# Mamba and SwiGLU layer: two of four time blocks weighed on ScalarE and summed in PSUM instead of one

## The edit

Two of the four time blocks of each state (`UPPER`) are weighed by ScalarE and turned back into PSUM, as one was; VectorE adds the other two (`LOWER`). The lower blocks share one PSUM bank, the upper ones another, and the sums of the upper blocks take two banks; `gt` has four buffers, `acc` two time blocks in place of three. The normalising of all chunks but the last is done by GpSimd's `tensor_scalar` instead of ScalarE's activation. Each group of silus is cut in two parts, in successive beats, between the same two table loads. The tables of beats are set anew. The last chunk's tail turns two sums instead of three.

```diff
-FILL_AT = {"xin0": (-1, -1), "xin1": (-1, 0), "xin2": (1, 1), "xin3": (4, 4), "yt0": (4,), "yt1": (6,), "yt2": (7,),
-           "yt3": (7,), "conv0": (8,), "o0": (12, 12, 12, 13), "conv1": (14,), "o1": (17, 17, 17, 17),
-           "o2": (17, 17, 17, 17), "o3": (18, 18, 18, 19), "conv2": (19,), "res0": (21, 21), "conv3": (22,),
-           "res1": (24, 25), "res2": (25, 25), "res3": (26, 26), "x1t0": (31,), "x1t1": (31,), "gate0": (34, 34),
-           "gate1": (34, 35), "gate2": (37, 37), "gate3": (38, 38), "gate4": (38, 38), "gate5": (38, 38),
-           "dtb": (40, 41, 42, 43), "up0": (43, 43), "dt0": (45,), "ct": (46,), "up1": (46, 46), "dt1": (46,),
-           "up2": (48, 49), "dt2": (49,), "up3": (50, 50), "up4": (52, 52), "up5": (52, 52), "dt3": (52,),
-           "down0": (54, 54, 55, 55, 56, 56), "down1": (56, 56, 57, 57, 57, 57), "down2": (58, 58, 58, 58, 58, 59),
-           "down3": (60, 60, 60, 61, 61, 61)}
+FILL_AT = {"xin0": (0, 1), "xin1": (1, 1), "xin2": (2, 3), "yt0": (5,), "yt1": (6,), "xin3": (6, 6), "conv0": (7,),
+           "o0": (13, 13, 13, 15), "conv1": (14,), "o1": (17, 17, 17, 17), "o2": (17, 18, 18, 18), "conv2": (18,),
+           "o3": (19, 19, 19, 20), "res0": (21, 21), "conv3": (21,), "res1": (24, 26), "res2": (26, 26),
+           "res3": (27, 29), "x1t0": (34,), "x1t1": (34,), "gate0": (34, 34), "gate1": (34, 34), "gate2": (36, 37),
+           "gate3": (38, 38), "gate4": (38, 39), "gate5": (40, 40), "dtb": (40, 41, 41, 42), "up0": (43, 45),
+           "dt0": (44,), "up1": (47, 47), "ct": (47,), "dt1": (48,), "up2": (48, 49), "up3": (50, 50), "dt2": (51,),
+           "up4": (51, 51), "up5": (52, 52), "dt3": (52,), "down0": (53, 54, 54, 54, 54, 55),
+           "down1": (55, 56, 56, 56, 56, 57), "down2": (58, 58, 58, 58, 59, 59), "down3": (61, 62, 62, 63, 63, 63)}
...
-FILL_BANKS, HT_BANKS = 2, 2
-REST = 3
-TURN_AT, ADD_AT, WEIGH_AT, BACK_AT = (4, 4, 5, 6), (5, 6, 7), (6,), (9,)
-GT = 3
-READ_AT = {"conv0": 12, "conv1": 18, "conv2": 22, "conv3": 26, "ct": 48, "down0": 57, "down1": 60, "down2": 60,
-           "down3": 62, "dt0": 48, "dt1": 50, "dt2": 52, "dt3": 57, "dtb": 45, "gate0": 37, "gate1": 37, "gate2": 39,
-           "gate3": 40, "gate4": 41, "gate5": 41, "o0": 15, "o1": 18, "o2": 18, "o3": 21, "res0": 25, "res1": 27,
-           "res2": 29, "res3": 29, "up0": 45, "up1": 48, "up2": 50, "up3": 51, "up4": 52, "up5": 52, "x1t0": 32,
-           "x1t1": 33, "xin0": 3, "xin1": 3, "xin2": 5, "xin3": 6, "yt0": 5, "yt1": 6, "yt2": 8, "yt3": 8}
-BEAT = {"gate y": [8, 10, 12, 14], "times u": [54, 55, 59, 61], "x1 low": [33, 33], "mean": [23, 64],
-        "rstd": [24, 64], "shift": [26, 65], "norm": [27, 68], "silu uz": 31, "silu gate": 43,
-        "first skip": [6, 6, 8, 8]}
+FILL_BANKS = 2
+UPPER = LOWER = 2
+TURN_AT, WEIGH_AT, ADD_AT, BACK_AT = (4, 4, 5, 6), (5, 7), (5, 7), (8, 9)
+GT = 4
+READ_AT = {"conv0": 15, "conv1": 18, "conv2": 20, "conv3": 26, "ct": 50, "down0": 56, "down1": 59, "down2": 60,
+           "down3": 63, "dt0": 48, "dt1": 50, "dt2": 52, "dt3": 55, "dtb": 45, "gate0": 36, "gate1": 37, "gate2": 39,
+           "gate3": 40, "gate4": 41, "gate5": 42, "o0": 16, "o1": 18, "o2": 19, "o3": 22, "res0": 24, "res1": 27,
+           "res2": 31, "res3": 32, "up0": 46, "up1": 47, "up2": 50, "up3": 50, "up4": 51, "up5": 53, "x1t0": 34,
+           "x1t1": 34, "xin0": 2, "xin1": 6, "xin2": 6, "xin3": 11, "yt0": 6, "yt1": 7}
+BEAT = {"gate y": [10, 11, 11, 14], "times u": [53, 54, 55, 61], "x1 low": [35, 35], "mean": [23, 65],
+        "rstd": [24, 65], "shift": [27, 67], "norm": [33, 68], "silu uz": 33, "silu gate": 44,
+        "upper skip": [5, 5, 7, 7]}
...
         h = sb("h", [P, 2, DB, T + 1])
         carry = sb("carry", [P, NS, DB])
-        acc = sb("acc", [P, 2, REST, DI])
...
         nmr = sb("nmr", [P, TT])
         da = [bank(f"da{n}") for n in range(2)]
-        ht = [bank(f"ht{n}") for n in range(HT_BANKS)]
-        ht_first = bank("ht_first")
...
                     mm = nc.tensor.transpose(bank[:, m * P:(m + 1) * P], h[:, n % 2, m, t * P:(t + 1) * P], ident[:, :])
                 return mm
-            def turn_first(i, n):
+            def turn_upper(i, n, k):
                 pe.wait_ge(h_ready, i * NH + (n + 1) * DB)
-                after(pe, gt_ready, i * NS + n)
-                turn(ht_first, n, 0).then_inc(first_turned, 1)
-            def turn_rest(i, n, t):
+                after(pe, gt_ready, i * NUP + n * UPPER + k)
+                turn(ht_upper, n, k).then_inc(upper_turned, 1)
+            def turn_lower(i, n, k):
                 pe.wait_ge(h_ready, i * NH + (n + 1) * DB)
-                q = n * REST + t - 1
-                before = q - HT_BANKS
-                if 0 <= before < REST:
-                    pe.wait_ge(acc_begun, i * REST + before + 1)
+                before = n * LOWER + k - 1
+                if 0 <= before < LOWER:
+                    pe.wait_ge(acc_begun, i * LOWER + before + 1)
                 else:
-                    after(pe, acc_done, i * NSUM + (before if before < 0 else before - REST) + 1)
-                turn(ht[q % HT_BANKS], n, t).then_inc(ht_ready, 1)
-            def turn_back(i, n):
-                if n == 0:
-                    after(pe, first_done, i * DB)
-                pe.wait_ge(gt_ready, i * NS + n + 1)
+                    after(pe, acc_done, i * NSUM + max(before - LOWER + 1, 0))
+                turn(ht_lower, n, UPPER + k).then_inc(lower_turned, 1)
+            def turn_back(i, n, k):
+                if n == 0 and k == 0:
+                    after(pe, upper_done, i * DB)
+                pe.wait_ge(gt_ready, i * NUP + n * UPPER + k + 1)
                 for m in range(DB):
-                    mm = nc.tensor.matmul(y_first[:, m * P:(m + 1) * P], lhsT=gt[:, (i * NS + n) % GT, m * P:(m + 1) * P],
-                                          rhs=ident[:, :], is_transpose=True, start=(n == 0 and m == 0),
-                                          stop=(n == NS - 1 and m == DB - 1), skip_group_check=True)
+                    mm = nc.tensor.matmul(y_upper[m // 2][:, (m % 2) * HALF + k * P:(m % 2) * HALF + (k + 1) * P],
+                                          lhsT=gt[:, (n * UPPER + k) % GT, m * P:(m + 1) * P], rhs=ident[:, :],
+                                          is_transpose=True, start=(n == 0 and k == 0 and m % 2 == 0),
+                                          stop=(n == NS - 1 and k == UPPER - 1 and m % 2 == 1),
+                                          skip_group_check=True)
                 mm.then_inc(gt_back, 1)
             def turns(i, beat, first, last):
-                for t, at in enumerate(TURN_AT):
+                for j, at in enumerate(TURN_AT + BACK_AT):
                     due_now = state_due(at, i, beat)
-                    if due_now is not None and in_steps(at, beat, first, last):
-                        if t:
-                            turn_rest(*due_now, t)
-                        else:
-                            turn_first(*due_now)
-                due_now = state_due(BACK_AT[0], i, beat)
-                if due_now is not None and in_steps(BACK_AT[0], beat, first, last):
-                    turn_back(*due_now)
+                    if due_now is None or not in_steps(at, beat, first, last):
+                        continue
+                    c, n = due_now
+                    if j >= len(TURN_AT):
+                        turn_back(c, n, j - len(TURN_AT))
+                    elif j % 2:
+                        turn_lower(c, n, j // 2)
+                    else:
+                        turn_upper(c, n, j // 2)
             pe.wait_ge(win_loaded, 16)
             pe.wait_ge(ident_ready, 1)
...
                         act.wait_ge(softplus_step, done + 2)
                         nc.scalar.activation(d, d, ACT.Ln, bias=1.0).then_inc(softplus_step, 1)
-            def silu_uz(c, par):
-                nc.scalar.preload_act_table_set(SILU_SET)
+            def silu_u(c, par):
                 act.wait_ge(conv_raw, (c + 1) * DB)
                 nc.scalar.activation(u[:, par, :, :], u[:, par, :, :], ACT.Silu).then_inc(u_ready, 1)
+            def silu_z(c, par):
                 act.wait_ge(res_raw, (c + 1) * DB)
                 nc.scalar.activation(z[:, par, :, :], z[:, par, :, :], ACT.Silu).then_inc(z_ready, 1)
-                nc.scalar.preload_act_table_set(EXP_SET)
-            def silu_g(c):
-                nc.scalar.preload_act_table_set(SILU_SET)
-                act.wait_ge(gate_raw, (c + 1) * HB)
-                nc.scalar.activation(kb[:, :, :], kb[:, :, :], ACT.Silu).then_inc(gate_ready, 1)
-                nc.scalar.preload_act_table_set(EXP_SET)
+            def silu_g(c, half):
+                blocks = slice(half * HB // 2, (half + 1) * HB // 2)
+                act.wait_ge(gate_raw, c * HB + (half + 1) * HB // 2)
+                nc.scalar.activation(kb[:, blocks, :], kb[:, blocks, :], ACT.Silu).then_inc(gate_ready, 1)
```

(119 more changed lines are left out.)

42 lines of the change are left out of this document (23 added, 19 removed).

## The computation

```python
x_in, res = split(x @ W_in)                      # 256 -> 2 x 512
x_conv = silu(causal_dw_conv(x_in, conv_w, conv_b))
dt, Bm, Cm = split(x_conv @ W_x, [16, 32])       # 16 states
delta = softplus(dt @ W_dt + b_dt)
A = -exp(A_log)
# per token, for 512 channels x 16 states:
h = exp(delta * A) * h + delta * Bm * x_conv
y = sum_n(h * Cm) + x_conv * D
x = layernorm(x + (y * silu(res)) @ W_out)
h = silu(x @ w_gate.T / 127) * (x @ w_up.T / 127)   # 768 wide
x = layernorm(x + h @ (w_down.T / 127))
```

## Where the time went without the edit

| | |
|---|---|
| median of three runs | 2082.88 us |
| profiled execution, its own time | 2082.83 us |
| span of its records | 2081.0 us |
| granted TensorE clock, mean | 0.925 of full speed |
| busy TensorE (PE), weight loads (PEld) | 1670.7 us, 1198.0 us |
| busy VectorE (DVE) | 1912.1 us |
| busy ScalarE (ACT) | 1526.7 us |
| busy GpSimd (POOL) | 1609.0 us |

### One profiled run, no edit

The page is one execution under the profiler, slowest core; times in us unless marked ns, Lnnn a source line. Parts: engine busy times, 40 slices in busy tenths (PEclk is TensorE's granted clock), DMA queues, the critical chain, the costliest instruction groups (busy, mean ns, idle before and its releaser), DMA issues.

```text
span 2081.0 us, 30251 instructions
## 1 busy us (share of the span) xinstructions
PE 1670.7 (80%) x8880; PEld 1198.0 (58%) x8880; DVE 1912.1 (92%) x2312; ACT 1526.7 (73%) x2578; POOL 1609.0 (77%) x1500
## 2 busy tenths in 40 slices
PE   6667788887888788787888888878787888888768
PEld 2445555655656566565655656556565655656657
DVE  3999998999999999998999999999998999999996
ACT  5665877778687686977778687686877768677664
POOL 2788787887878878787887978778787887978871
PEclk9979999998999989999998999999999998999799
DMA  6303122131222303122141221303213041220100
GB/s 225 128 32 122 42 91 92 32 133 51 100 74 72 112 32 124 60 75 99 39 135 42 91 92 54 130 32 112 72 62 112 32 142 42 92 82 32 61 21 21
DMA packets 82243, 165.98 MB, mean 80 GB/s; under 512 B 9874, under 2 KB 27538, under 8 KB 82083
## 3 DMA queue, kind: packets, MB, share of 16 engines
q1 hardware_dynamic: 82082, 164.05, 23.0%
HBM read 88.00 MB, written 8.91 MB: 47 GB/s over the span
## 4 chain that ended last, share of the span: by engine, by line
POOL 25%; PE 24%; DVE 18%; ACT 17%; issue 13%; DVEq 1%; DMA 1%; SPq 0%; POOLq 0%; ACTq 0%
POOL dbu L1029 16%; DVE h L1187 13%; PE fill L481 6%; PE fill L555 5%; PE ht L612 5%; DVE acc L1200 3%; POOL delta L277 3%; POOL du L279 3%; ACT da L923 3%; ACT kb L842 3%; PE fill L504 2%; POOL kb L1019 2%; PE fill L535 2%; PE ht_first L612 1%; ACT z L816 1%
## 5 line engine op out<-in xcount | busy, mean ns | idle before, releaser
L1029 POOL TENSOR_TENSOR dbu<-du,brep 128x512 f32<-128x512 f32 x1024 | 1318.2, 1303 | 336.7 <-DVE h L1187 294.7
L1187 DVE TENSOR_TENSOR_SCAN h<-da,carry,dbu 128x512 f32<-128x512 f32 x960 | 1209.6, 1273 | 30.7 <-ACT da L923 28.3
L923 ACT ACTIVATE da<-delta,a_s 128x512 f32<-128x512 f32 x960 | 656.5, 688 | 455.1 <-DVE h L1187 449.2
L1200 DVE SCALAR_TENSOR_TENSOR acc<-ht,ct,acc 128x512 f32<-128x512 f32 x720 | 524.0, 728 | 55.3 <-PE ht L612 55.0
L612 PE MATMUL ht<-ident,h 128*128 128x128 f32 x3072 | 477.8, 287 | 81.3 <-DVE acc L1200 81.0
L612 PEld LDWEIGHTS ht<-ident,h 128*128 128x128 f32 x3072 | 388.0, 149 | 213.3 <-issue 103.1
L612 PE MATMUL ht_first<-ident,h 128*128 128x128 f32 x1024 | 178.7, 301 | 107.5 <-DVE h L1187 107.3
L481 PE MATMUL fill<-xt_s,win_s 128*128 128x512 f32 x460 | 222.2, 606 | 50.8 <-ACT xin L767 18.8
L612 PEld LDWEIGHTS ht_first<-ident,h 128*128 128x128 f32 x1024 | 126.2, 152 | 221.9 <-DVE h L1187 172.1
L932 ACT ACTIVATE gt<-ht_first,ct 128x512 f32<-128x512 f32 x256 | 171.9, 671 | 27.8 <-PE ht_first L612 27.8
L564 PE MATMUL fill<-wd_s,kb 128*128 128x256 f32 x720 | 172.8, 382 | 0.0
(11 more groups left out here) (184 smaller groups left out, 1820.6 us busy)
## 6 DMA issues: line engine op xcount, KB each, us to landing
brep<-b_rows SPq DMA_DIRECT2D x128, 512.0 KB, 3.8
xs<-xin SPq DMA_DIRECT2D x244, 256.0 KB, 2.5
xr<-x SPq DMA_DIRECT2D x16, 512.0 KB, 4.2
xt_s<-x_t SPq DMA_DIRECT2D x15, 512.0 KB, 4.2
out<-xr SPq DMA_DIRECT2D x15, 512.0 KB, 3.4
h<-xin SPq DMA_DIRECT2D x8, 256.0 KB, 3.0
win_s<-w_in SPq DMA_DIRECT2D x2, 512.0 KB, 5.2
dbu<-xin SPq DMA_DIRECT2D x4, 256.0 KB, 2.9
```

Source lines behind the costliest of these rows:

```text
L923: nc.scalar.activation(dst[:, :], delta[:, par, m, :], ACT.Exp, scale=a_s[:, m, n:n + 1])\
L1029: nc.gpsimd.tensor_tensor(dbu[:, beat % DBU, :], du[:, par, m, :], brep[:, n // PIECE % 2, n % PIECE, :], ALU.mult).then_inc(dbu_ready, 1)
L1187: nc.vector.tensor_tensor_scan(h[:, n % 2, m, 0:T], da[beat % 2][:, :] if slot is None else da_ahead[:, slot, :], dbu[:, beat % DBU, :], c ...
L1200: nc.vector.scalar_tensor_tensor(out=acc[:, par, k, :], in0=ht[q % HT_BANKS][:, :], scalar=ct[:, par, 1 + k, n:n + 1], in1=acc[:, par, k, ...
```

## On the chip

The kernel now needs 3.1% less time.

The kernel after takes 2015.97 us (median of four runs, 2014.76 to 2024.69) against 2082.74 us: ratio 0.9691, 95% interval 0.967 to 0.9711, 67 us less. Its profiled execution spans 2013.0 us, 68.0 us less than before.

The account below looks back on a forecast made before the run. VectorE was taken to bound the kernel, at 117.6 us per 125 us stretch. Relief of 175 us (VectorE deciding) gave 1908 us, 83 us (TensorE deciding) 2000 us; a value between was taken, about 1960 us, range 1900 to 2050.

Parts of the forecast that it names:

- VectorE still deciding: Whole kernel, fast end: VectorE keeps setting the pace, all 16 x 10.9 = 175 us come back, giving 1908 us.
- TensorE deciding: Whole kernel, slow end: TensorE sets the pace, with about 7 us slack a chunk; 83 us come back, giving 2000 us.
- An addition is worth 0.728 us, 10.9 us a chunk.: VectorE's weighted additions: 15 fewer in a chunk at 0.728 us each, taking 10.9 us off VectorE.
- The longest engine becomes TensorE, at 112.4 us a chunk.: TensorE gains 16 groups of four turnings back, reaching about 112.4 us a chunk; longest engine's time falls from 117.6.
- ScalarE 101.3 us a chunk, GpSimd 106.5.: Per chunk: ScalarE gains 16 weighings, loses eight normalisings and one start of a sum; GpSimd gains those normalisings, 5.9 us.
- The way to the other side: TensorE waits for a bank to empty before each second turning: 0.5 us in 256 states, 2128 us; slower given 0.14.

## Looking back

### Why the prediction's direction and range held, and where its reasons failed

The forecast was 1960 us, in a range of 1900 to 2050, with 0.83 on faster; the kernel took 2015.97 us against 2082.74. The step that failed is its sum: it priced the change by the busy times of the engines and took 1908 us (VectorE still deciding) and 2000 us (TensorE deciding) as the two ends. The result lies above both: 123 us of gain were forecast and 67 measured. The forecast said that beats would wait for one another more, but the sum gave these waits nothing and went below its own TensorE end. That the range held is in part luck, for nothing in the forecast told the beats of the change from others, and with the beats of before the same change took 2170.2 us.

**The main cause of the 67 us.** VectorE does 240 weighted additions fewer, and the tables of beats were set for it; only both together gain. With the silus and the normalising as in the kernel after, moving the second block at the old beats cost 79 us (2090.8 to 2170.2), and at the new beats gained 128 us (2143.7 to 2016.0); the new beats without the move cost 53 us. In chunks 2 to 14 VectorE's work fell from 118.2 to 109.9 us each and its idle time rose from 7.4 to 11.4, so that a chunk got 4.3 us shorter. The higher granted clock (0.93 to 0.98) does not explain that: chunks of the kernel before took the same 126 us at 0.92 and at 0.95. In chunk 0, with no back beside it, all 9.7 us came through.

**"An addition is worth 0.728 us, 10.9 us a chunk."** Mis-sized. From scan to scan it adds 0.65 us, as VectorE's instructions overlap by about 0.08 us when nothing is waited for. That makes about 9.7 us a chunk; 8.3 were measured in chunks 2 to 14 (109.9 us busy, where 106.7 were forecast); about 1 us of the difference is the four scans of each chunk that read `da` from SBUF, which took 1.79 us each instead of 1.57.

**"The longest engine becomes TensorE, at 112.4 us a chunk."** Wrong. It went from 103.3 to 105.0 us, though the turnings back doubled from 161.7 to 313.8 us in their rows: most of its other groups got shorter (the output projection's products took 390 ns instead of 425), while the clock was granted at 0.98 of full speed in chunks 2 to 14 instead of 0.93. How much of that is the clock, and how much that TensorE's rows overlap and stretch with its waits, was not separated. VectorE stayed the busiest, at 109.9 us. Nor did one engine hold what came back: leaving out half of the turnings back gained 14 us for 66 us of TensorE's work, narrowing the second weighing 11 us for 72 us of ScalarE's.

**"With VectorE still deciding, all 175 us come back."** Wrong even with nothing else changed. The kernel before with its third addition cut to 8 columns sheds 99.6 us of VectorE's work and gains 44 us: the waits for ScalarE's exponentials grow from 28.3 to 55.5 us. VectorE was the busiest engine before, but at many beats ScalarE, for one, was ready only just in time.

**"ScalarE 101.3 us a chunk, GpSimd 106.5."** Near: 100.0 and 104.0. A normalising of 128x256 took GpSimd 64.9 us / 120 = 0.54 us and not the 0.79 taken from the tensor_scalar of 128x512, and the copies of the carried states took 48.5 us instead of 78.0: before, 32 of the 255 ran beside a scan that reads `da` from SBUF and took 1.12 us instead of 0.19, and after none did. Moving the normalising looked like a side matter; put back on ScalarE in the kernel after it cost 22 us, while on GpSimd in the kernel before, together with the split silus, it gained nothing (2090.8 us).

**The way to the other side** (TensorE, in order, waits before each second turning for the bank to be emptied; 2128 us) names a mechanism that exists, but the forecast gave the new tables of beats no place in its sum. With the whole change at the beats of before it stands in the trace: 143.0 us of waits of TensorE for the weighing, up to 6.4 us in one, in a kernel of 2170.2 us. The new beats bring that wait to 11.9 us. Not all of the difference is won for TensorE, whose wait before the gate's products rises from 0.3 to 67.8 us; both waits stand at ScalarE's silus with their table loads.

Open: which entries of the tables do it. They were tried as one. The silus' beats relative to the weighings explain the waits for the weighing, 131 us of TensorE's time; VectorE's idle time differs by 11 us a chunk between the two tables, and how much of it hangs on that wait was not separated. VectorE also waited directly on ScalarE at the old beats: 113.1 us for the exponentials, 86.7 at the new ones, and 52.2 us for the copies before `x1t`, the turned input of SwiGLU, where the new ones have none; and 93.7 us for the turned lower blocks, 40.8 at the new ones.

### What to carry to other kernels

Where several engines in order pass work round through few buffers, the busy times give the ceiling of a gain, and the placing of the long uninterruptible pieces (here the silus with their table loads) against the hand-overs through a single buffer decides how much comes, and its sign. Move work and set the order anew as one change, and judge neither alone: here each alone was slower. Price an instruction that follows others without a wait from start to start. Before counting on an engine's relief, narrow the one instruction and measure; here that gave 0.44 us for each us of work taken off.

### What the runs showed of the hardware that was not expected

A scan with both its streamed inputs in SBUF (`da_ahead` and `dbu`) varies, one with `da` in PSUM does not. The tile and source views after, then the tile view before (duration min/median/max in ns, first and last start):

```profile
L1206 DVE TENSOR_TENSOR_SCAN h<-da_ahead,carry,dbu x64: 1252/1420/3187, 95.9 to 1933.3; 128x512 f32<-128x512 f32 x64
```
```profile
L1206 DVE TENSOR_TENSOR_SCAN h<-da,carry,dbu x960: 1248/1273/1286, 45.2 to 1966.6; 128x512 f32<-128x512 f32 x192
```
```profile
L1187 DVE TENSOR_TENSOR_SCAN h<-da_ahead,carry,dbu x64: 1252/1560/1897, 100.8 to 2002.3; 128x512 f32<-128x512 f32 x64
```

The longest took 3187 ns for the usual 1273, and the 64 of them 113.3 us after for 98.1 before. The long ones follow what GpSimd does beside them. One in the kernel after:

```profile
935.64 2.49 POOL L1036 TENSOR_TENSOR dbu<-du,brep 128x512 f32<-128x512 f32 x2
936.08 4.31 DVE L1206 TENSOR_TENSOR_SCAN h<-da_ahead,carry,dbu 128x512 f32<-128x512 f32 x2
...
939.29 3.40 POOL L1036 TENSOR_TENSOR dbu<-du,brep 128x512 f32<-128x512 f32 x2 [1.17 <-DVE h L1206]
```

The same place with the normalising put back on ScalarE, where the scan starts later behind its exponential:

```profile
948.56 2.50 POOL L1044 TENSOR_TENSOR dbu<-du,brep 128x512 f32<-128x512 f32 x2 [0.38 <-DVE h L1202]
950.74 2.58 DVE L1202 TENSOR_TENSOR_SCAN h<-da_ahead,carry,dbu 128x512 f32<-128x512 f32 x2 [0.44 <-ACT da_ahead L932]
952.22 3.39 POOL L1044 TENSOR_TENSOR dbu<-du,brep 128x512 f32<-128x512 f32 x2 [1.16 <-DVE h L1202]
```

In the first, GpSimd's products run on for 2.05 us beside the scan, which ends 1.1 us after them; in the second they run on for 0.32 us. Over the 16 chunks the first such scan took 3.06 us on average in the kernel after, with GpSimd's products beside it for 2.0 us, and 1.44 us with the normalising on ScalarE, with 0.36 us of them beside it; all 64 took 113.3 and 87.4 us. It goes the other way too: a product that GpSimd starts beside such a scan took up to 2.2 us for the usual 1.27. The Trainium skill (GPSIMD Engine Reference, Key points) says that GpSimd shares its SBUF interfaces with VectorE and that they contend when VectorE runs with two SBUF inputs. The trace agrees, with 3.06 us against 1.44 for the same scan.

A table load took 1283 ns at all 64 places in the chunks, and in the timeline of the change at the old beats the silu behind one began 0.02 us after its end (1008.92 + 1.28, then 1010.22). The Trainium skill (ScalarE: Activation LUTs, What ACT_TABLE_LOAD costs) gives about 1283 ns for the load, and about 1380 ns for a drain beside it. The trace agrees with the first; between the load and its neighbours no such drain is seen.

TensorE's busy time answered weakly to its number of instructions: in the kernel after with half of its turnings back left out, 1024 instructions fewer took off 66 us, at a granted clock of 0.953 instead of 0.968, where their 0.153 us each would have made 157.
